# A selective scan with its states split 7 and 9 between two engines' products, decays in PSUM, and the whole convolution on TensorE

## What was changed

The 16 states are split: the first 7 have their product with B made by GpSimd into SBUF (two buffers) and their decays written by ScalarE into PSUM (one buffer); the other 9 have their product with B made by VectorE into PSUM, from a copy of the drive in PSUM, and their decays in SBUF. VectorE runs two scans a step, over 987 and 1,269 columns. GpSimd multiplies all 16 states by C, in two instructions; only in the last step of all VectorE takes 9 of them. The third channel block is convolved on TensorE too; the three convolutions stand at steps 2 and 3. ScalarE's copies of projections that TensorE makes late in a step stand one step later, between the two sets of decays.

```diff
 GT = GB * L
 HG = GT // 2
 NG = BATCH // GB
 GTILES = GT // TP
-CP = 2
+CP = MD
 KI = GB * MD
 CW = NS * L
+NP = 7
+PW = NP * L
+DW = CW - PW
 PADL = L + 6
...
         dAf = work[:, W_IN + W_BC:W_IN + W_BC + W_DA]
         Xf = work[:, W_IN + W_BC + W_DA:]
         bc = bcf.rearrange("p (s w n) -> p s w n", s=2, w=2)
-        dA = dAf.rearrange("p (s n) -> p s n", s=2)
+        dA = dAf[:, 0:2 * DW].rearrange("p (s n) -> p s n", s=2)
+        inc_p = dAf[:, 2 * DW:].rearrange("p (s n) -> p s n", s=2)
         X = Xf.rearrange("p (s n) -> p s n", s=3)
...
 
         px = ctx.enter_context(nc.psum_tensor("px", [128, 6, 512], F32))
         pg = ctx.enter_context(nc.psum_tensor("pg", [128, 2, 512], F32))
-        inc = px[:, 0:5, :].rearrange("p a n -> p (a n)")[:, 0:CW]
+        inc = px[:, 0:3, :].rearrange("p a n -> p (a n)")[:, 0:DW]
+        drive = px[:, 2, DW - 2 * 512:DW - 2 * 512 + L]
+        dA_p = px[:, 3:5, :].rearrange("p a n -> p (a n)")[:, 0:PW]
         py = px[:, 5, 0:MD * L]
...
             def copy_u(it, m, src=pg):
 
                 act.wait_ge(u_mm, MD * it + m + 1)
-                if m < CP:
-                    need(act, conv_mm, CP * (it - 1) + m + 1)
-                else:
-                    need(act, conv_d, it)
+                need(act, conv_mm, CP * (it - 1) + m + 1)
                 nc.scalar.activation(upad[:, m, :, 3:3 + L].rearrange("p (a b) t -> p a b t", a=2),
                                      src[:, :, 0:HG].rearrange("p a (b t) -> p a b t", b=2), ACT.Copy).then_inc(u_cp, 1)
 
-            def first_tap(it, s, d):
-
-                m, o = CP, 0 if d == 0 else 6
+            def conv_taps(it, d, m):
+
+                need(act, conv_mm, CP * it + m // 2)
+                for k in range(4):
+                    last = nc.scalar.activation(diag_conv[:, m % 2, k, :], ident[:, :], ACT.Copy, scale=conv_w[:, d, m, k:k + 1])
+                last.then_inc(taps_rdy, 1)
+
+            def copy_conv(it, s, d, m, src=pg):
+
+                act.wait_ge(conv_mm, CP * it + m + 1)
                 need(act, du_d, it - 1)
-                need(act, dA_rdy, KI * (it - 1))
-                act.wait_ge(u_cp, MD * (it + 1))
-                nc.scalar.activation(delta[:, s, m, :].rearrange("p (b t) -> p b t", b=GB), upad[:, m, :, o:o + L], ACT.Identity,
-                                     bias=chan[:, d, 0, m:m + 1], scale=conv_w[:, d, m, 0:1]).then_inc(tap_act, 1)
-
-            def conv_taps(it, d):
-
-                need(act, conv_mm, CP * it)
-                for m in range(CP):
-                    for k in range(4):
-                        last = nc.scalar.activation(diag_conv[:, m, k, :], ident[:, :], ACT.Copy, scale=conv_w[:, d, m, k:k + 1])
-                last.then_inc(taps_rdy, 1)
-
-            def copy_conv(it, s, d, m, src=pg):
-
-                act.wait_ge(conv_mm, CP * it + m + 1)
                 nc.scalar.activation(halves(delta[:, s, m, :]), src[:, :, 0:HG], ACT.Identity, bias=chan[:, d, 0, m:m + 1]).then_inc(c_cp, 1)
 
             def silu_u(it, s):
 
                 act.wait_ge(c_cp, CP * (it + 1))
-                act.wait_ge(conv_d, it + 1)
                 need(act, op_mm, 2 * (it - 1))
                 nc.scalar.activation(us[:, s], delta[:, s], ACT.Silu).then_inc(us_rdy, 1)
 
...
                 act.wait_ge(exp_d, it + 1)
                 nc.scalar.activation(delta[:, s], delta[:, s], ACT.Ln, bias=1.0).then_inc(sp_rdy, 1)
 
-            def decay(it, s, d, k):
+            def own_decays(it, s, d, k):
 
                 b, m = k // MD, k % MD
                 if k == 0:
                     act.wait_ge(delta_d, it + 1)
                 need(act, scan_d, KI * it + k - 1)
-                rows = dA[:, k % 2, :].rearrange("p (n t) -> p n t", n=NS)
                 t0, t1 = (1, L) if d == 0 else (0, L - 1)
-                for n in range(NS):
-                    last = nc.scalar.activation(rows[:, n, t0:t1], delta[:, s, m, b * L + t0:b * L + t1], ACT.Exp,
-                                                scale=negA[:, d, m, n:n + 1])
+                step = delta[:, s, m, b * L + t0:b * L + t1]
+                rows = by_state(dA[:, k % 2, :])
+                for n in range(NP, NS):
+                    last = nc.scalar.activation(rows[:, n - NP, t0:t1], step, ACT.Exp, scale=negA[:, d, m, n:n + 1])
                 last.then_inc(dA_rdy, 1)
 
-            def early_steps(it, k, e):
+            def psum_decays(it, s, d, k):
+
+                b, m = k // MD, k % MD
+                t0, t1 = (1, L) if d == 0 else (0, L - 1)
+                step = delta[:, s, m, b * L + t0:b * L + t1]
+                if k == 0:
+                    act.wait_ge(zero_col, 2 * it + 1)
+                else:
+                    act.wait_ge(scan_p, KI * it + k)
+                rows = by_state(dA_p)
+                for n in range(NP):
+                    last = nc.scalar.activation(rows[:, n, t0:t1], step, ACT.Exp, scale=negA[:, d, m, n:n + 1])
+                last.then_inc(dAp_rdy, 1)
+
+            def copies_behind(it, k, e):
+
+                if k in (1, 2):
+                    copy_u(it + 1, k)
+                if k in (3, 4):
+                    copy_conv(it + 1, e, e, k - 2)
+                if k in (7, 8):
+                    copy_dt(it + 1, e, e, 2 * (k - 7))
+                if k >= 9:
+                    copy_z(it + 1, e, k - 9)
+
+            def copies_ahead(it, k, e):
 
                 if k == 0:
                     copy_u(it + 1, 0)
-                    conv_taps(it + 1, e)
+                    conv_taps(it + 1, e, 0)
                 if k == 1:
-                    copy_u(it + 1, 1)
-                    copy_u(it + 1, 2)
-                    first_tap(it + 1, e, e)
+                    conv_taps(it + 1, e, 1)
                 if k == 2:
                     copy_conv(it + 1, e, e, 0)
-                if k == 3:
-                    copy_conv(it + 1, e, e, 1)
-
-            def late_steps(it, k, e):
-
+                    conv_taps(it + 1, e, 2)
                 if k == 5:
                     silu_u(it + 1, e)
                 if k == 6:
                     copy_dbl(it + 1)
                 if k == 7:
-                    copy_dt(it + 1, e, e, 0)
                     copy_dt(it + 1, e, e, 1)
                 if k == 8:
-                    copy_dt(it + 1, e, e, 2)
                     softplus_exp(it + 1, e)
                 if k == 9:
                     softplus_ln(it + 1, e)
...
@@ -556,14 +558,16 @@
                     e = 1 - d
                     more = d == 0 or not last
                     for k in range(KI):
-                        decay(it, d, d, k)
+                        own_decays(it, d, d, k)
+                        if more:
+                            copies_behind(it, k, e)
+                        psum_decays(it, d, d, k)
                         if not more:
                             last_steps(k)
                             continue
-                        early_steps(it, k, e)
-                        if begins(it) and k == 4:
+                        copies_ahead(it, k, e)
+                        if begins(it) and k == 3:
                             silu_z(0, 0)
-                        late_steps(it, k, e)
 
 
...
 
             def conv(it, d, m, dst=pg):
 
+                pe.wait_ge(taps_rdy, CP * it + m + 1)
                 if m == 0:
-                    pe.wait_ge(taps_rdy, it + 1)
                     pe.wait_ge(u_cp, MD * it + (2 if begins(it) else 3))
-                elif begins(it):
+                elif m == 1 and begins(it):
                     pe.wait_ge(u_cp, 3)
                 else:
-                    pe.wait_ge(c_cp, CP * it + m)
+                    pe.wait_ge(c_cp, CP * it + (m - 1 if begins(it) else m))
                 for half in range(2):
                     for k in range(4):
                         o = k if d == 0 else 6 - k
-                        last = nc.tensor.matmul(dst[:, half, 0:HG], diag_conv[:, m, k, :],
+                        last = nc.tensor.matmul(dst[:, half, 0:HG], diag_conv[:, m % 2, k, :],
                                                 upad[:, m, 2 * half:2 * half + 2, o:o + L], start=(k == 0), stop=(k == 3))
                 last.then_inc(conv_mm, 1)
 
             def sum_states(it, d, k, last=False):
 
                 b, m = k // MD, k % MD
-                cm = by_pool(it, k, last)
                 dst = py[:, m * L:(m + 1) * L]
                 if m == 0:
                     need(pe, y_part, GB * it + b)
                 nc.tensor.matmul(dst, diagD[:, d, m, :], us[:, d, m, b * L:(b + 1) * L],
                                  start=(m == 0), stop=False, skip_group_check=True)
-                pe.wait_ge(hc_vec, KI * it + k + 1)
-                for n in range(cm, NS):
-                    nc.tensor.matmul(dst, ident[:, :], X[:, k % 3, n * L:(n + 1) * L], start=False, stop=False, skip_group_check=True)
-                pe.wait_ge(hc_pool, KI * it + k + 1)
```

(185 more changed lines are left out.)

6 lines of the change are left out of this document (removed).

## The program it belongs to

```python
def _mamba(x, in_w, conv_w, conv_b, xproj_w, dt_w, dt_b, Alog, Dskip, out_w):
    B, L, _ = x.shape
    xz = jnp.einsum('bld,ed->ble', x, in_w)
    u, z = jnp.split(xz, 2, axis=-1)
    u_c = causal_depthwise_conv(u, conv_w)          # 4 taps
    u = jax.nn.silu(u_c + conv_b)
    x_dbl = jnp.einsum('bld,ed->ble', u, xproj_w)
    dt, Bm, Cm = jnp.split(x_dbl, [DT_RANK, DT_RANK + D_STATE], axis=-1)
    delta = jax.nn.softplus(jnp.einsum('blr,dr->bld', dt, dt_w) + dt_b)
    A = -jnp.exp(Alog)
    dA = jnp.exp(jnp.einsum('bld,dn->bldn', delta, A))
    dBu = jnp.einsum('bld,bln,bld->bldn', delta, Bm, u)
    def step(h, inp):
        dA_t, dBu_t, C_t = inp
        h = dA_t * h + dBu_t
        return h, jnp.einsum('bdn,bn->bd', h, C_t)
    _, ys = jax.lax.scan(step, h0, (dA, dBu, Cm))   # along time
    y = ys + u * Dskip
    y = y * jax.nn.silu(z)
    return jnp.einsum('bld,od->blo', y, out_w)
out = _mamba(x, forward weights) + flip(_mamba(flip(x), backward weights))
```

## The kernel as it stood

| | before |
|---|---|
| device time, median of 3 runs | 1223.33 us (1221.7 to 1230.63) |
| profiled execution: its own time | 1224.97 us |
| profiled execution: span | 1222.9 us |
| mean granted TensorE clock | 0.897 |
| PE busy | 1014.3 us (83%) |
| DVE busy | 1021.6 us (84%) |
| ACT busy | 779.6 us (64%) |
| POOL busy | 565.0 us (46%) |

### Its profile

One profiled execution on the slowest core, in us unless ns is written; L12 is line 12 of the kernel. 1 busy time (PEld: TensorE's weight loads), 2 busy tenths in 40 slices (PEclk: granted clock), 3 DMA queues, 4 the chain that ended last, 5 costly groups with the idle time before them and its releaser, 6 DMA issues. The chain is left out here.

```text
span 1222.9 us, 18513 instructions
## 1 busy us (share of the span) xinstructions
PE 1014.3 (83%) x6422; PEld 915.5 (75%) x6422; DVE 1021.6 (84%) x1024; ACT 779.6 (64%) x2092; POOL 565.0 (46%) x192
## 2 busy tenths in 40 slices
PE   3978779898897979788897798965899449999997
PEld 2856668777776867787786787855788339999996
DVE  2668999999999999999999999899975665665563
ACT  0377998798869869787977986875461103333332
POOL 1003555455445454545545545444542056666664
PEclk8967899999988999999899899887888659999999
DMA  8240332223322223222233222330341912223232
GB/s 196 62 158 1 108 123 77 76 83 108 116 79 76 77 84 137 88 76 79 77 99 131 76 77 76 104 117 31 128 127 31 290 36 41 40 39 42 43 40 26
DMA packets 40454, 106.21 MB, mean 87 GB/s; under 512 B 10413, under 2 KB 27583, under 8 KB 32190
## 3 DMA queue, kind: packets, MB, share of 16 engines
q1 hardware_dynamic: 30718, 95.60, 24.3%
q0 software_dynamic: 9520, 9.61, 5.5%
q10 hardware_dynamic: 144, 0.07, 0.0%
HBM read 96.01 MB, written 8.44 MB: 85 GB/s over the span
## 5 line engine op out<-in xcount | busy, mean ns | idle before, releaser
L1417 POOL TENSOR_TENSOR work<-work 128x1974 f32<-128x1974 f32 x96 | 417.6, 4351 | 511.4 <-DVE work L1110 511.4
L502 ACT ACTIVATE work<-acts,negA 128x140 f32<-128x140 f32 x1536 | 474.0, 399 | 31.9 <-DVE work L1103 31.7
L1103 DVE TENSOR_TENSOR_SCAN work<-work,px 128x2256 f32<-128x2256 f32 x96 | 465.2, 4846 | 13.9 <-ACT work L502 11.7
L764 PE MATMUL px<-work,ident 128*128 128x141 f32 x2672 | 372.2, 300 | 6.1 <-POOL work L1417 6.0
L764 PEld LDWEIGHTS px<-work,ident 128*128 128x128 f32 x2672 | 364.2, 206 | 8.5 <-POOL work L1417 8.0
L1090 DVE TENSOR_TENSOR px<-acts,work 128x2256 f32<-128x2256 f32 x96 | 241.0, 2511 | 2.9
L677 PE MATMUL pg<-xT,work 96*128 (+1 forms) x360 | 105.8, 441 | 25.8 <-ACT acts L459 14.7
L1401 POOL DMA_INDIRECT out<-acts,xp_w x43 | 88.5, 2058 | 75.4 <-DMA out<-acts,xp_w 65.1
L677 PEld LDWEIGHTS pg<-xT,work 96*128 96x128 f32 x360 | 70.7, 206 | 46.9 <-issue 30.8
L757 PE MATMUL px<-acts,diagD 128*128 128x141 f32 x192 | 49.0, 341 | 68.0 <-DVE acts L1128 68.0
L631 ACT ACTIVATE acts<-pg,acts 128x128 f32<-128x128 f32 x132 | 38.9, 365 | 103.1 <-PE pg L954 103.1
(11 more groups left out here) (165 smaller groups left out, 1097.0 us busy)
## 6 DMA issues: line engine op xcount, KB each, us to landing
work<-bc_rows SPq DMA_DIRECT2D x64, 1128.0 KB, 8.4
work<-in_W2b SPq DMA_DIRECT2D x8, 579.0 KB, 10.3
work<-in_W1T SPq DMA_DIRECT2D x8, 576.0 KB, 9.7
work<-in_patches SPq DMA_DIRECT2D x1, 2304.0 KB, 23.2
out<-h SPq DMA_DIRECT2D x1, 1440.0 KB
normalised<-acts SPq DMA_DIRECT2D x2, 480.0 KB
work<-in_patches SPq DMA_DIRECT2D x1, 768.0 KB, 8.0
work<-in_b SPq DMA_DIRECT2D x8, 96.0 KB, 11.0
```

Source lines behind the costliest of these rows:

```text
L502: last = nc.scalar.activation(rows[:, n, t0:t1], delta[:, s, m, b * L + t0:b * L + t1], ACT.Exp, scale=negA[:, d, m, n:n + 1])
L764: end = nc.tensor.matmul(dst, ident[:, :], X[:, k % 3, n * L:(n + 1) * L], start=False, stop=(n == cm - 1), skip_group_check=True)
L1103: nc.vector.tensor_tensor_scan(x, dec, add, 0.0, ALU.mult, ALU.add).then_inc(scan_d, 1)
L1417: nc.gpsimd.tensor_tensor(x, x, bc[:, b % 2, 1, 0:o], ALU.mult).then_inc(hc_pool, 1)
```

## A guess before measuring

The limit was to move from VectorE to GpSimd and TensorE, near 90 us each, at 95 to 96 us a pass; seven passes save about 33 us, the last about 12, sum 45: 1178 us, range 1148 to 1222.

## Timing with the edit

Slower: a run takes 2.1% more time than it did.

| | before | after |
|---|---|---|
| device time, median (4 runs each) | 1225.54 us (1221.70 to 1230.63) | 1252.46 us (1250.06 to 1252.69) |
| profiled execution: own time / span | 1224.97 / 1222.9 us | 1252.24 / 1250.4 us |
| ratio, after to before | | 1.0213, 95% interval 1.0169 to 1.0256 |
| granted TensorE clock, mean | 0.897 | 0.891 |

The change made the kernel slower by 2.1%; 1178 us had been forecast. The groups of after, by line and shape, 300 to 500 us, answer to the earlier trace rows; the columns are the same.

The account below looks back on a forecast made before the run.

Parts of the forecast that it names:

- The saving on VectorE: Scan stage: VectorE saves 1.25 us a step, 15 a pass, plus 2.4 from the taps, needing about 80 us a pass.
- GpSimd at about 90 us and TensorE at 88 to 91 a pass: Scan stage: GpSimd's products cost about 90 us a pass with handovers; TensorE, with 4 us more convolution, needs 88 to 91.
- The step that failed: Scan-stage pass: GpSimd and TensorE, near 90 us each and waiting for each other, make 95 to 96 us, against 100.
- loses some lead with single-buffered decays: ScalarE in the scan stage: keeps its 84 us a pass but loses some lead; no size given for that loss.
- The other side: GpSimd held up by VectorE's multiply and copy: 9.1 us a step, 109 a pass, about 1290 us; slower by over 1%: 0.13.
- The last pass: Last of the scan stage's eight passes: no next pass to prepare, keeps much of VectorE's 15 us, saves about 12.

## Review

### Why the prediction was wrong

**The main cause.** The change took 12.7 us of work a pass from VectorE (100.7 to 88.0 us busy), and none of it reached the end, because a pass is two stretches under different limits. In steps 0 to 8 of its twelve steps TensorE, busy for 74.3 of 78.5 us, and ScalarE, which copies what TensorE makes and writes the decays in the same program order, now set the pace; the added convolution is 4 us of work there. In steps 9 to 11 VectorE sets it, and its two softplus operations went from 1.89 and 1.91 to 3.37 and 3.21 us, because GpSimd, now busy for 88 of 106 us, reads SBUF beside them. With three of the third block's four convolution taps left out of TensorE the kernel took 1234.8 us, with GpSimd's products beside the softplus cut to one state each 1223.4, with both 1209.4, against 1252.5 for the change and 1225.5 before it. The 1209.4 us are still 31 above the forecast, with passes of 99.1 to 99.4 us. Part of that may be the output projection, which the change moves from steps 3 and 4 to steps 4 and 5 and for which ScalarE then waits 24.4 us over the stage (4.6 before), in a step that grew from 8.0 to 10.3 us; no run tested it.

**The saving on VectorE: the mechanism right, the size too large.** I forecast 15 us a pass and 2.4 for the taps, and about 80 us of VectorE work; the trace has a saving of 12.7 and 88.0 us of work. The scan in two parts costs 0.14 us more a step, not 0.06, the copy of the drive 0.29, not 0.2, and the softplus 2.8 us more a pass, for which the sum had no term. (It also started from 97 us of work in a pass of 100 us; a whole pass of before had 100.7 in 103.5, and the seven passes took 103.2 us on average.)

**GpSimd at about 90 us and TensorE at 88 to 91 a pass: right.** They measured 87.8 and 88.3 us.

**The step that failed: "two engines near 90 us, in program order and waiting for each other, I put at 95 to 96 us".** The pass measured 105.6 us, by the median of seven. This was a guess from sums over a pass, and a sum over a pass can't show that TensorE has 74.3 us of its work in the first 78.5 us and 14.0 us in the last 27.2. Cut at step 9, the trace shows the two parts, 78.5 and 27.2 us, each near the most loaded engine's work (74.3 of TensorE, 26.4 of VectorE). Work doesn't level out between them, as each engine's order is fixed.

**ScalarE "loses some lead with single-buffered decays": not the cause.** VectorE waited 124.2 us for those decays, and the wait looks like a missing buffer. With the wait of the buffer taken away and all the work kept, VectorE waited 127.1 us and the kernel took 1254.7. With the decays moved ahead of the copies the wait fell to 88.9 us, VectorE's wait for TensorE's sums rose from 14.5 to 35.1, and the kernel took 1251.5. In step 2 of the pass shown ScalarE was late because TensorE, without a gap, was: it stood 3.30 us for a convolution, and 55.3 us for convolutions over the stage.

**The other side: the right pair of engines, the wrong instruction.** I named a collision of GpSimd with VectorE's multiply and copy, at 1290 us. Those did not collide (the multiply kept 1.48 us, the copy 0.29): the multiply reads its drive from PSUM, and the copy writes it there. Those that did are the operations that the diff does not touch, the softplus pair, and, in the run that put the three taps back on VectorE, those: 5.18 us for three instead of 2.4, and 1284.9 us for the kernel. The Trainium skill (SBUF — State Buffer, Who interferes with whom) gives the rule that parts the two groups: two SBUF inputs contend with a GpSimd instruction that reads SBUF, at most one does not, outside VectorE's two-port modes. The trace agrees: 3.37 and 3.21 us with two, 1.48 with one. No run put the drive back into SBUF. By the rule the instructions to look for were in the kernel before the change already.

**The last pass: wrong.** I forecast 12 us; it took 113.2 us before and 112.9 after between its first and last scan. VectorE's busy time there fell only from 98.5 to 90.1 us, and TensorE was busy for 85.4 and 85.8 us at a mean granted clock of 0.80 in both. No run tested this pass by itself, so what holds it stays open. Open is also how much of the 10 us that the kernel before loses, when the convolution goes to TensorE and the output projection to steps 4 and 5 (1236.6 us), is the convolution's: ScalarE waits 42.1 us for that projection there, 4.6 in the kernel before, and no run took the two apart.

### What to carry to other kernels

Work that several engines do in a fixed order is budgeted by stretch, not by pass: where the engine with the most work changes within a pass, each stretch costs at least its own maximum, and what is taken from one engine counts only where that engine sets the pace. When GpSimd gets more to do, list every VectorE instruction that reads twice from SBUF, the untouched ones too, and see what will stand beside it (the last row below shows that others can be caught too). When work is added to one engine's order, look also at what moves behind it and at who waits for that. A long wait names the engine that was late and not the reason; give it its buffer without the work changed, and see whether it leads.

### What the runs showed that I had not expected

Small, exact differences pass through a chain of four engines unchanged: with GpSimd's products beside the softplus cut to one state, the two operations took 2.76 us less, step 9 became 2.7 us shorter, and ten of the eleven other steps kept their length to 0.1 us. But with the third sequence's sums taken out of PSUM 5 us earlier, TensorE had 5.7 us less to wait in its longest wait, and the kernel took 1253.6 us. The 32 instructions behind that wait take 6.04 us in the changed kernel, where the same 32 take 4.03 us in steps 0 to 4, at a granted clock of 1.00 (2.4 GHz). The granted clock was still 1.00 until 500 us, 0.50 (1.2 GHz) from 501 to 510, and 1.00 again from 511. Ahead of its fall TensorE had stood for 2.7 us, worked for 2.1 on a projection, and stood again from 497.2; ahead of its rise it had worked without a gap from 505.95. The length of that last wait alone does not set the price: in the run where it was 3.00 us, the 32 instructions behind it took 6.46 us, at 0.50 until 508.

```profile
505.95 0.84 PE L762 MATMUL px<-acts,diagD 128*128 128x141 f32 x2 [8.74 <-DVE acts L1141]
506.58 6.04 PE L770 MATMUL px<-work,ident 128*128 128x141 f32 x32
```

A VectorE instruction that was short in every other place can be caught as well: one normalisation of 0.37 us took 2.93 us in the last pass of after, where GpSimd had a product of 2.91 us beside it. In the kernel before none of the 24 took over 0.38 us. It reads one row of SBUF and two columns of one element; what singled out this one of 24 was not tested.

```profile
L1155 DVE TENSOR_SCALAR acts<-h,mean,rstd x24: 366/369/2928, 860.2 to 980.5; 94x192 f32<-94x192 f32 x24
```
